# Softmax division placed behind the products with V, and transposed copies shared by two engines

### What is the reference?

```python
def _L2_gnn_ref(h, W, adj):
    ...
    qkv = h @ W
    qkv = qkv.reshape(Bn, Nn, 3, H, HEAD_DIM).transpose(2, 0, 3, 1, 4)
    q, k, v = (qkv[0], qkv[1], qkv[2])
    mask = jnp.where(adj == 0, -jnp.inf, 0.0)
    scores = jnp.einsum('bhid,bhjd->bhij', q, k) / np.sqrt(HEAD_DIM) + mask
    attn = jax.nn.softmax(scores, axis=-1)
    out = jnp.einsum('bhij,bhjd->bhid', attn, v)
    return out.transpose(0, 2, 1, 3).reshape(Bn, Nn, OUT_DIM)
...
x = _layernorm(x + _L2_gnn_ref(x, L2_gnn_W, adj), axis=-1)
```

### What was edited?

The exponentials are transposed undivided. The reciprocals of the row sums are taken once for a batch and half the rows, written out over 32 columns for each head (128 x 128 for four heads), transposed by TensorE into bank 7 and copied to `att_out` by ScalarE. The products with V run once per batch, for four heads and 256 rows, into bank 2, and VectorE multiplies them by the transposed reciprocals in `att_out`. The units are put in the order batch, heads, rows. Of the eight transposed copies of a turn ScalarE keeps three (units 1, 4 and 6), VectorE takes five; the exponentials and the transposed copies have eight buffers each, where there were four.

```diff
@@ -173,8 +173,8 @@
             CELL, hs_hi, hs_lo = stage(("CELL", [P, 5, 512], F32), ("hs_hi", [P, 5, 512], F32R),
                                        ("hs_lo", [P, 5, 512], F32R))
 
-        att_out, stk, spl = stage(("att_out", [P, TOK], F32), ("stk", [P, 2, 2, HEADS, 512], F32R),
-                                  ("spl", [P, 2, 4, 512], F32R))
+        att_out, stk, spl, pts = stage(("att_out", [P, TOK], F32), ("stk", [P, 2, 2, HEADS, 512], F32R),
+                                       ("spl", [P, 2, 4, 512], F32R), ("pts", [P, 8, 512], F32))
 
         vv_hi, vv_lo, e_hi, e_lo = stage(("vv_hi", [P, TOK], F32R), ("vv_lo", [P, TOK], F32R),
                                          ("e_hi", [P, 4, 512], F32R), ("e_lo", [P, 4, 512], F32R))
...
@@ -213,14 +213,27 @@
         xs_r = lambda u: ring[:, 8 + u, :]
 
 
-        pr = lambda j: ring[:, j % 4, :]
-        pt = lambda j: ring[:, 4 + j % 4, :]
+        pr = lambda j: ring[:, j, :]
+        pt = lambda j: pts[:, j, :]
         vr = lambda u: ring[:, 10 + u, :]
-
-
-        Q_AT, K_AT, V_AT, OUT_AT, V_COPY_AT = 0, 1, 3, 5, 6
-
-        EXP_LAG, NORM_LAG, TURN_LAG, TURN_COPY_LAG, AV_LAG = 1, 2, 4, 4, 6
+        rc_r = lambda b, r: ring[:, 12, (2 * b + r) * P:(2 * b + r + 1) * P]
+
+        def parts(j):
+
+            return j // 2 % 2, j // 4, j % 2
+
+        Q_AT, K_AT, V_AT, V_COPY_AT = 0, 1, 3, 6
+
+        EXP_LAG, TURN_LAG, RC_LAG, AV_LAG, RC_COPY_LAG, OUT_LAG = 1, 3, 2, 5, 6, 7
+        ACT_TURNS = (1, 4, 6)
+
+        def turned(j, by_act):
+
+            n = sum(i in ACT_TURNS for i in range(j + 1))
+            return n if by_act else j + 1 - n
+
+        N_ACT = len(ACT_TURNS)
+        N_DVE = 8 - N_ACT
 
         def unit(t, u, j, lag, total):
...
@@ -363,7 +376,7 @@
                     sp.wait_ge(s[name], t + 1)
                 for h in range(HEADS):
                     if h % 2 == 0 and past(t, 2):
-                        sp.wait_ge(s["s_done"], 8 * t + (4 * (h // 2) - 12))
+                        sp.wait_ge(s["s_done"], 8 * t + (2 * (h // 2) - 10))
                     for r, (q, w) in enumerate(((0, 2), (0, 3), (1, 2), (1, 3))):
                         sp.dma_start(stk[r * DH:(r + 1) * DH, u, :, h, :].bitcast(F32),
                                      spl[h * DH:(h + 1) * DH, u, q:w + 1:w - q, :].bitcast(F32))\
...
@@ -674,31 +687,43 @@
                     w = unit(t, u, j, 0, T)
                     if w:
                         t0, _, j0 = w
+                        r = parts(j0)[2]
                         dve.wait_ge(s["s_done"], 8 * t0 + (j0 + 1))
-                        if j0 >= 4 or past(t0, 1):
-                            dve.wait_ge(s["ex"], 8 * t0 + (j0 - 3))
-                            dve.wait_ge(s["tp"], 8 * t0 + (j0 - 3))
+                        if past(t0, 1):
+                            dve.wait_ge(s["tp"], 8 * t0 + (j0 - 7))
                         dve.sem_inc(s["max_on"], 1)
                         for h in range(2):
                             ins = dve.tensor_tensor_reduce(pr(j0)[:, h * N:(h + 1) * N], bank[3 + j0 % 2][:, h * N:(h + 1) * N],
-                                                           mbias[:, j0 % 2, h, :], -1.0, -NEG, ALU.add, ALU.min,
+                                                           mbias[:, r, h, :], -1.0, -NEG, ALU.add, ALU.min,
                                                            den[:, j0, h:h + 1])
                         ins.then_inc(s["mx"], 1)
-                    w = unit(t, u, j, NORM_LAG, T)
-                    if w:
+                    w = unit(t, u, j, RC_LAG, T)
+                    if w and w[2] % 4 == 3:
                         t1, _, j1 = w
+                        b = j1 // 4
                         dve.wait_ge(s["ex"], 8 * t1 + (j1 + 1))
-                        dve.reciprocal(den[:, j1, 4:6], den[:, j1, 2:4]).then_inc(s["rc"], 1)
-                        dve.wait_ge(s["rc"], 8 * t1 + (j1 + 1))
-                        for h in range(2):
-                            ins = dve.tensor_scalar(pr(j1)[:, h * N:(h + 1) * N], pr(j1)[:, h * N:(h + 1) * N],
-                                                    den[:, j1, 4 + h:5 + h], None, ALU.mult)
-                        ins.then_inc(s["nrm"], 1)
-                    if j == OUT_AT:
-                        old = older(t, u, k, 2, T)
-                        if old:
-                            dve.wait_ge(s["av"], 8 * old[0] + 8)
-                            dve.tensor_copy(att_out[:, cols(old[0], W)], bank[7 - 5 * old[1]][:, :]).then_inc(s["av_c"], 1)
+                        if past(t1, 1):
+                            dve.wait_ge(s["rc_t"], 2 * t1 + (b - 1))
+                        for r in range(2):
+                            one = den[:, 4 * b + r:4 * b + r + 3:2, 2:4].rearrange("p x (h o) -> p x h o", o=1)
+                            ins = dve.reciprocal(rc_r(b, r).rearrange("p (x h c) -> p x h c", x=2, h=2),
+                                                 one.to_broadcast([P, 2, 2, DH]))
+                        ins.then_inc(s["rc"], 1)
+                    w = unit(t, u, j, TURN_LAG, T)
+                    if w and w[2] not in ACT_TURNS:
+                        t2, _, j2 = w
+                        dve.wait_ge(s["tp"], 8 * t2 + (j2 + 1))
+                        if past(t2, 1):
+                            dve.wait_ge(s["av"], 2 * t2 + (j2 // 4 - 1))
+                        dve.tensor_copy(pt(j2), bank[5 + j2 % 2][:, :]).then_inc(s["tp_d"], 1)
+                    w = unit(t, u, j, OUT_LAG, T)
+                    if w and w[2] % 4 == 3:
+                        t3, _, j3 = w
+                        b = j3 // 4
+                        o = att_out[:, cols(t3, W)][:, b * N:(b + 1) * N]
+                        dve.wait_ge(s["av"], 2 * t3 + (b + 1))
+                        dve.wait_ge(s["rc_c"], 2 * t3 + (b + 1))
+                        dve.tensor_tensor(o, bank[2][:, b * N:(b + 1) * N], o, ALU.mult).then_inc(s["av_c"], 1)
                     for at_j, pe_done, hi, lo, x, scale in ((Q_AT, "q_pe", "q_hi", "q_lo", 0, DH ** -0.5),
                                                             (K_AT, "k_pe", "k_hi", "k_lo", 1, 1.0)):
                         if j == at_j and inside(t, T):
...
@@ -711,7 +736,7 @@
                                                      spl[:, u, 2 * x, :].bitcast(F32), ALU.mult, ALU.subtract)\
                                 .then_inc(s[lo], 1)
             over(dve, T, 2, attend, 4)
-            dve.wait_ge(s["av_c"], T)
+            dve.wait_ge(s["av_c"], 2 * T)
             norm("3", lambda t, u: dve.tensor_tensor(v_r(u), X[:, cols(t, W)], att_out[:, cols(t, W)], ALU.add))
 
             def edges(t, u, k):
...
@@ -943,22 +968,31 @@
                     if w:
                         t0, _, j0 = w
                         act.wait_ge(s["mx"], 8 * t0 + (j0 + 1))
+                        if past(t0, 1):
+                            act.wait_ge(s["rc"], 2 * t0 + (j0 // 4 - 1))
                         for h in range(2):
                             ins = act.activation(pr(j0)[:, h * N:(h + 1) * N], pr(j0)[:, h * N:(h + 1) * N], ACT.Exp,
                                                  scale=-1.0, bias=den[:, j0, h:h + 1],
                                                  accum_out=den[:, j0, 2 + h:3 + h])
                         ins.then_inc(s["ex"], 1)
-                    w = unit(t, u, j, TURN_COPY_LAG, T)
-                    if w:
+                    w = unit(t, u, j, TURN_LAG, T)
+                    if w and w[2] in ACT_TURNS:
                         t2, _, j2 = w
                         act.wait_ge(s["tp"], 8 * t2 + (j2 + 1))
-                        if j2 >= 4 or past(t2, 1):
-                            act.wait_ge(s["av"], 8 * t2 + (j2 - 3))
-                        act.activation(pt(j2), bank[5 + j2 % 2][:, :], ACT.Copy).then_inc(s["tp_c"], 1)
+                        if past(t2, 1):
+                            act.wait_ge(s["av"], 2 * t2 + (j2 // 4 - 1))
+                        act.activation(pt(j2), bank[5 + j2 % 2][:, :], ACT.Copy).then_inc(s["tp_a"], 1)
+                    w = unit(t, u, j, RC_COPY_LAG, T)
+                    if w and w[2] % 4 == 3:
+                        t3, _, j3 = w
+                        b = j3 // 4
+                        act.wait_ge(s["rc_t"], 2 * t3 + (b + 1))
+                        act.activation(att_out[:, cols(t3, W)][:, b * N:(b + 1) * N], bank[7][:, b * N:(b + 1) * N],
+                                       ACT.Copy).then_inc(s["rc_c"], 1)
                     if j == V_COPY_AT and inside(t, T):
                         act.wait_ge(s["v_pe"], t + 1)
                         if past(t, 2):
-                            act.wait_ge(s["av"], 8 * (t - 1))
+                            act.wait_ge(s["av"], 2 * (t - 1))
                         act.activation(vr(u), bank[0][:, :], ACT.Copy).then_inc(s["v_c"], 1)
                     for at_j, pe_done, hi, x, scale in ((Q_AT, "q_pe", "q_hi", 0, DH ** -0.5),
```

(50 more changed lines are left out.)

### Where does the old version spend its time?

The page is one execution under the profiler, slowest core; times in us unless marked ns, Lnnn a source line. Parts: engine busy times, 40 slices in busy tenths (PEclk is TensorE's granted clock), DMA queues, the critical chain, the costliest instruction groups (busy, mean ns, idle before and its releaser), DMA issues.

```text
span 952.0 us, 17738 instructions
## 1 busy us (share of the span) xinstructions
PE 868.2 (91%) x5328; PEld 665.6 (70%) x5328; DVE 715.9 (75%) x1935; ACT 666.4 (70%) x1502; POOL 61.4 (6%) x98
## 2 busy tenths in 40 slices
PE   5998798988999899999967779999999989898996
PEld 4663337887778799987842247777777764898996
DVE  6348795766798887786579769999999986456674
ACT  2557495555988777775546669999999979443486
POOL 1000001110001010000001000000000000112111
PEclk9998999999999999999989979999999999998899
DMA  3260001000000000000000077667667620000022
GB/s 100 77 221 28 0 0 45 1 0 2 22 1 1 23 1 1 1 1 1 1 0 0 10 168 159 141 146 163 139 139 170 138 46 0 1 1 0 23 67 89
DMA packets 42913, 50.60 MB, mean 53 GB/s; under 512 B 6384, under 2 KB 24944, under 8 KB 42352
## 3 DMA queue, kind: packets, MB, share of 16 engines
q1 hardware_dynamic: 41440, 49.57, 21.4%
q10 hardware_dynamic: 1296, 0.42, 0.2%
q0 software_dynamic: 128, 0.00, 0.0%
HBM read 12.21 MB, written 4.19 MB: 17 GB/s over the span
## 4 chain that ended last, share of the span: by engine, by line
PE 70%; DVE 15%; ACT 6%; issue 5%; SPq 1%; DMA 1%; DVEq 0%; ACTq 0%
PE bank L1029 65%; PE bank L1237 5%; DVE ring L608 2%; ACT hl_hi L886 2%; DVE ring L667 1%; ACT y_hi L906 1%; DVE ring L683 1%; DVE hl_lo L653 1%; DVE ring L643 1%; DVE X L570 1%; DVE hl_hi L651 1%; ACT ring L867 1%; DVE ring L631 1%; DVE ring L669 1%; SPq L368 1%
## 5 line engine op out<-in xcount | busy, mean ns | idle before, releaser
L929 ACT ACTIVATE ring<-bank,bl 128x512 f32<-128x512 f32 (+1 forms) x252 | 154.3, 650 | 58.6 <-PE bank L1029 57.9
L947 ACT ACTIVATE ring<-ring,den 128x256 f32<-128x256 f32 x256 | 127.5, 501 | 17.3 <-DVE den L683 17.2
L683 DVE CUSTOM_DVE_ANT_0 ring<-bank,mbias 128x256 f32<-128x256 f32 x256 | 98.0, 420 | 15.8 <-PE bank L1029 10.2
L1029 PE MATMUL bank<-hl_hi,w_hi 128*128 128x512 f32 (+1 forms) x252 | 93.8, 372 | 5.1 <-DVE hl_lo L653 2.8
L1029 PE MATMUL bank<-hl_lo,w_hi 128*128 128x512 f32 (+1 forms) x252 | 93.4, 370 | 0.0
L1029 PE MATMUL bank<-hl_hi,w_lo 128*128 128x512 f32 (+1 forms) x252 | 93.2, 370 | 0.0
L418 POOL COPY ring<-X 128x512 f32 (+1 forms) x64 | 43.5, 680 | 739.3 <-PE bank L1029 407.3
L694 DVE TENSOR_SCALAR ring<-ring,den 128x256 f32<-128x256 f32 x256 | 83.3, 368 | 4.6
L1029 PE MATMUL bank<-ring 128*32 128x128 f32 (+1 forms) x1032 | 83.4, 279 | 0.0
L1029 PE MATMUL bank<-stk 128*128 128x256 f32 x256 | 73.7, 370 | 6.1 <-DMA stk<-spl 5.4
L1237 PE MATMUL bank<-ident,ring 128*128 128x128 f32 x512 | 77.1, 273 | 1.4 <-DVE ring L694 1.4
(11 more groups left out here) (205 smaller groups left out, 2122.2 us busy)
## 6 DMA issues: line engine op xcount, KB each, us to landing
stk<-spl SPq DMA_DIRECT2D x256, 128.0 KB, 2.4
ring<-in_x_tok SPq DMA_DIRECT2D x32, 128.0 KB, 2.2
X<-in_x_feat SPq DMA_DIRECT2D x4, 1024.0 KB, 8.7
out_x<-ring SPq DMA_DIRECT2D x32, 128.0 KB, 1.8
ring<-in_wih_t SPq DMA_DIRECT2D x4, 256.0 KB, 2.7
ring<-in_whh_t SPq DMA_DIRECT2D x4, 256.0 KB, 3.1
adjs<-in_adj SPq DMA_DIRECT2D x1, 256.0 KB, 3.0
adjt<-in_adj_t SPq DMA_DIRECT2D x1, 256.0 KB, 3.3
```

The costliest lines, as they stand in the source:

```text
L683: ins = dve.tensor_tensor_reduce(pr(j0)[:, h * N:(h + 1) * N], bank[3 + j0 % 2][:, h * N:(h + 1) * N], mbias[:, j0 % 2, h, :], -1.0, -NEG, ...
L929: act.activation(ring[:, 2 * gate + u, 0:width], bank[2 * gate + u][:, 0:width], ACT.Tanh if gate == 2 else ACT.Sigmoid, bias=bl[:, p - 1, ...
L947: ins = act.activation(pr(j0)[:, h * N:(h + 1) * N], pr(j0)[:, h * N:(h + 1) * N], ACT.Exp, scale=-1.0, bias=den[:, j0, h:h + 1], accum_ou ...
L1029: return pe.matmul(o, l, r, start=first, stop=last)
```

### What were the times without the change?

| | before |
|---|---|
| median time of 3 runs | 955.26 us (953.37 to 956.58) |
| the profiled execution's own time | 953.81 us |
| span of the profile | 952.0 us |
| PE busy, share of the span | 868.2 us, 91% |
| DVE busy | 715.9 us, 75% |
| ACT busy | 666.4 us, 70% |
| 650 to 700 us (attention): PE, DVE, ACT busy of 50 us | 50.00, 47.86, 47.56 |
| granted clock of TensorE in that stretch | 1.00 |

### What happened to the run time?

The edit cost 3.2% of the run time.

The changed kernel takes 983.85 us (median of 4 runs, 980.96 to 990.48) beside 954.32 us for the kernel before (953.21 to 956.58): ratio 1.0318, 95% interval 1.029 to 1.0346. It is slower by 29.5 us. The profiled execution took 982.39 us, its span is 980.6 us.

A forecast was written before the change was run, and what follows sets the result against it. VectorE, ScalarE and TensorE were taken as busy almost without a gap, so the heavier VectorE sets the turn: 0.8 us more per turn (13 us) plus 0.3 us of new waits (5 us) gave 973 us, range 958 to 990.

The forecast's parts named there:

- 1.1 us over 16 turns: Attention turns: VectorE 0.8 us heavier per turn, 13 us in all, plus 0.3 us of new waits per turn, 5 us.
- A turn was read as 13.57 us: Attention stage: one turn of the kernel before taken as (781.0 - 577.4) / 15 = 13.57 us, with 16 turns.
- The price of a long reciprocal: VectorE: a reciprocal written over 128 columns costs 0.95 us, at 6.3 ns a column; four a turn cost 3.8 us.
- The way to the other side: VectorE: new reciprocals take about 0.3 us, VectorE drops 1.8 us per turn, kernel ends near 930 us; chance of faster 0.12.
- The weight on VectorE: VectorE per turn: 7.2 us of work removed and 8.0 us added, so 0.8 us heavier, 13 us in all.
- a pair costs 1.9 us: VectorE: reciprocals come in pairs of 1.9 us ahead of a copy that TensorE waits for.
- 0.3 us of new waits per turn: Attention turn: waits from reciprocal pairs ahead of a copy and from bursts of products with V, 5 us in all.
- the lighter TensorE would give nothing: Attention turn: an engine that gets lighter gives little unless the others do; TensorE and ScalarE no longer set the turn.
- 5.1 us a turn at the old rate: TensorE: products with V, 64 records of 128 columns become 32 of 256, 5.1 us as before, less if heads overlap.

### Why was the prediction right?

The main cause of the slowdown is shown: the change takes reciprocals over operands that are spread out to 128 columns, four a turn, and on VectorE each takes 0.92 us. With the same 16 row sums inverted in one short operation of 0.20 us per batch and spread by plain copies, all else kept, the kernel took 952.88 us in place of 983.85 us, level with the 954.31 us of the kernel before it. In the profiled execution the loss has three main parts. The 13 steady turns, as they are at full clock, went from 14.12 to 15.03 us each, which is 11.8 us. In six of them TensorE's clock also fell to half for 3.4 us, which added 9.8 us. The end of the loop took 7.3 us more.

- The forecast was slower, 973 us (958 to 990); 983.85 us was measured. Of the 28.6 us between the two profiled spans 18.8 us are left without the 9.8 us, and the forecast was 18 us. That the sum comes so near is in part luck: it spread 1.1 us over 16 turns, where 0.91 us over 13 turns and a longer end were measured.
- TensorE's clock was left out of the forecast, and its 9.8 us are most of the 10.9 us from the forecast to the measured time. Each of the seven falls in the attention loop came just after a wait of 1.72 or 1.81 us of TensorE for the late copy, and a turn with one took 16.67 us where the others took 15.03 us.
- A turn was read as 13.57 us, the mean of 15 intervals that take in the shorter last turns; a steady turn took 14.12 us. The sum adds differences, so it did not suffer by this.
- The price of a long reciprocal was right. It was put at 0.95 us from a single reciprocal of 256 columns that took 1.753 us and from those of 2 columns at 0.16 us; the 64 new ones took 0.921 us on average. The way to the other side, that they would cost 0.3 us like other operations of 128 columns, falls with that. The Trainium skill, "VectorE: DVE Perf Modes", section "Walkthrough: the 8-slice pipeline in each mode", says that the reciprocal runs as an iterative divide with a repeat count of 8. The traces show no divider, but the price fits: a copy of 128 columns took 0.224 us and a reciprocal 0.921 us.
- The weight on VectorE was too high. The forecast was 0.8 us more per turn; its busy time went from 13.56 to 13.87 us, 0.3 us more. A term of the sum was that a pair costs 1.9 us; two back to back took 1.76 us. The forecast also added means of single operations, which overlap when one follows another.
- The new waits were mis-sized the most: "0.3 us of new waits per turn", named as pairs standing ahead of a copy that TensorE waits for. The place was right, the size was not: VectorE's idle time went from 0.56 us a turn to 1.15 us at full clock, 0.6 us more, and to 2.92 us in a turn with the half clock. TensorE can run only two units ahead through two transposed banks, so a copy that is late by a pair stops TensorE for almost as long, 1.72 us once a turn. Putting that copy ahead of the pair, with the same instructions, gave 968.35 us: the place alone cost 15.5 us, about 7.7 us of it through the clock, which then fell once in the steady turns and not six times.
- That the lighter TensorE would give nothing was right for the changed kernel. The products with V were counted as 5.1 us a turn at the old rate, less if heads overlap. They overlap well: 54.2 us of busy time in 150 us before is 5.1 us a turn of 14.12 us, 20.8 us after is 2.2 us a turn of 15.77 us (the mean of nine turns there), for the same number of columns. Nothing of this showed in the time, because the turn hung on VectorE's pair.
- Left out of the forecast: the order of units asks for heads 2 and 3 two units earlier, and their DMAs are issued late. With long reciprocals this hardly shows (3.4 us of waiting in 150 us). With short ones it is TensorE's longest wait (11.0 us in the same stretch), and letting those DMAs start earlier, by moving K's product one step forward, took the kernel from 952.88 to 940.25 us. So that is part of where TensorE's saving went. With the short reciprocals a steady turn already took 13.67 us against 14.12 us before, but the end of the loop took 5.0 us more than before and hid the gain.

### What carries over to other kernels?

Divide or invert on the few numbers there are and spread the result with a copy: the cost of a reciprocal goes with the columns that it writes, 0.20 us for 8 and 0.92 us for 128. In a pipeline with two buffers between engines, ask of each long operation what stands behind it in program order: a copy that frees a buffer belongs ahead of it, which here was worth half of the loss without one instruction less. Look at the granted clock too: here TensorE's idle time cost more than its length, since the clock fell to half after some of the waits. And read a loop's turn from its steady turns, not from the first write to the last. A change of the order of units also moves the moment at which loaded data are needed; look for the wait on that load once the first bottleneck is gone.

### What did the runs show of the hardware?

- Products with 32 output rows overlapped when the four heads stood side by side. In the changed kernel four records of 256 columns start within 20 ns of one another, and the next four 195 to 220 ns later (from 701.93 us on); before, records of 128 columns start in pairs 14 ns apart, and the next pair 96 to 120 ns later (from 701.34 us on). The busy time was 54.2 us for 680 records of 128 columns before, 0.62 ns a column, and 20.8 us for 304 records of 256 columns after, 0.27 ns a column, 2.3 times less. The change put the heads in turn, where each head's four records had stood in a row, and doubled the columns of a record at once; what each gave was not told apart. The Trainium skill, "TensorE: Matmul & The Clock Gate", section "Measured speedup vs the span model", gives 2.38 for three column tiles of 32 output rows and 512 columns; here four heads side by side gave 2.3 over an order that still overlapped in pairs, so the two are of a size but not the same comparison.
- TensorE's granted clock fell to 0.50 (1.2 GHz) for 3.4 us at a time, four times in 600 to 750 us of the changed kernel, which makes the mean of 0.95 there. Each fall came just after a wait of 1.72 us of TensorE, but in the same 150 us five of the nine such waits were not followed by a fall. In the kernel before TensorE was busy 149.97 of the same 150 us, and the clock was 1.00 throughout.
- A fall of 3.4 us added 1.64 us to a turn of 15.03 us (16.67 us on average over the six turns with one), close to the 1.7 us that TensorE loses at half the pace.
